# One transposing DMA for a pair's two halves instead of two

## What was changed

The two DMAs that turn a pair's halves become one over both (128 x 3584 fp16, 28 tiles), issued when the low half is ready; the two of a context chunk become one in the same way, and it is issued ahead of the fourth pair's. Buffers, sizes and layouts stay. Each pair has one semaphore in place of two.

```diff
+        P_pair = [Pall[:, b * 4 * ROWS:(b + 1) * 4 * ROWS] for b in range(2)]
...
-            def turn_ctx(c, s):
-                sp.wait_ge((ctxhi_ready, ctxlo_ready)[s], c + 1)
-                sp.dma_start_transpose(tiles_of(ctxT[c % 2][s]), ctx_part[s].bitcast(U16)
-                                       ).then_inc(ctx_turned[c % 2], 16)
-
-            def turn_hi(t):
-                sp.wait_ge(phi_ready, t + 1)
+            def turn_ctx(c):
+                sp.wait_ge(ctxlo_ready, c + 1)
+                sp.dma_start_transpose(tiles_of(ctxT_pair[c % 2]), ctx_all.bitcast(U16)).then_inc(ctx_turned[c % 2], 16)
+
+            def turn_pair(t):
+                sp.wait_ge(plo_ready, t + 1)
                 skip_first(sp, pv_done, t - 1)
-                sp.dma_start_transpose(tiles_of(PT[t % 2][0]), P_part[t % 2][0].bitcast(U16)
-                                       ).then_inc(hi_turned[t % 2], 16)
-
-            def turn_lo(t):
-                sp.wait_ge(plo_ready, t + 1)
-                sp.dma_start_transpose(tiles_of(PT[t % 2][1]), P_part[t % 2][1].bitcast(U16)
-                                       ).then_inc(lo_turned[t % 2], 16)
-
-            turn_ctx(0, 0)
-            turn_ctx(0, 1)
+                sp.dma_start_transpose(tiles_of(PT_pair[t % 2]), P_pair[t % 2].bitcast(U16)).then_inc(turned[t % 2], 16)
+
+            turn_ctx(0)
...
-                    turn_hi(t)
                     if i + 1 < NC and k == SPLIT_AT:
-                        turn_ctx(i + 1, 0)
-                    turn_lo(t)
-                    if i + 1 < NC and k == SPLIT_AT:
-                        turn_ctx(i + 1, 1)
+                        turn_ctx(i + 1)
+                    turn_pair(t)
...
-                    skip_first(pool, lo_turned[b], i * (8 * HP) + k // 2 * 16)
+                    skip_first(pool, turned[b], i * (8 * HP) + k // 2 * 16)
                     pool.tensor_tensor(P_part[b][1], P32[b], P_part[b][0], ALU.subtract).then_inc(plo_ready, 1)
...
-                    skip_first(act, hi_turned[b], i * (8 * HP) + k // 2 * 16)
+                    skip_first(act, turned[b], i * (8 * HP) + k // 2 * 16)
                     nc.scalar.copy(P_part[b][0], P32[b]).then_inc(phi_ready, 1)
...
-                pe.wait_ge(hi_turned[b], i * (8 * HP) + (k // 2 * 16 + 16))
-                pe.wait_ge(lo_turned[b], i * (8 * HP) + (k // 2 * 16 + 16))
+                pe.wait_ge(turned[b], i * (8 * HP) + (k // 2 * 16 + 16))
```

More of the change, by code:

```diff
@@ L110, in perceiver_layer @@
         ctxT_all = part(2 * 2 * KH * ROWS // 2).bitcast(F16)
+        ctxT_pair = [ctxT_all[:, a * 2 * KH * ROWS:(a + 1) * 2 * KH * ROWS] for a in range(2)]
         ctxT = [[ctxT_all[:, (2 * a + s) * KH * ROWS:(2 * a + s + 1) * KH * ROWS] for s in range(2)] for a in range(2)]
@@ L126, in perceiver_layer @@
         PT_all = part(2 * 2 * ROWS).bitcast(F16)
+        PT_pair = [PT_all[:, b * 4 * ROWS:(b + 1) * 4 * ROWS] for b in range(2)]
         PT = [[PT_all[:, (2 * b + s) * 2 * ROWS:(2 * b + s + 1) * 2 * ROWS] for s in range(2)] for b in range(2)]
@@ L273, in perceiver_layer @@
         plo_ready = sem("plo_ready")
-        hi_turned = [sem(f"hi_turned{b}") for b in range(2)]
-        lo_turned = [sem(f"lo_turned{b}") for b in range(2)]
+        turned = [sem(f"turned{b}") for b in range(2)]
         pv_done = sem("pv_done")
@@ L421, in load_tail @@
                 if k == 0:
-                    sp.wait_ge(ctx_turned[(NC - 1) % 2], 16 * NC)
+                    sp.wait_ge(ctx_turned[(NC - 1) % 2], 8 * NC)
                 for r in (2 * k, 2 * k + 1):
@@ L1058, in _ @@
             pe.wait_ge(wlo_ready, 1)
-            pe.wait_ge(ctx_turned[0], 32)
+            pe.wait_ge(ctx_turned[0], 16)
             for n in range(4):
@@ L1134, in block_ @@
                         if p == 0:
-                            pe.wait_ge(ctx_turned[c], i * 16 + (32 + 16 * par))
+                            pe.wait_ge(ctx_turned[c], i * 8 + (16 + 8 * par))
                         for half in range(2):
```

## The program it belongs to

```python
def _L0_xattn_ref(x, context, Wq, Wk, Wv, Wo):
    # 16 heads of 64; x is 128 x 256, context is 12544 x 256
    q = (x @ Wq).reshape(B, L, H, DH).transpose(0, 2, 1, 3)
    k = (context @ Wk).reshape(B, R, H, DH).transpose(0, 2, 1, 3)
    v = (context @ Wv).reshape(B, R, H, DH).transpose(0, 2, 1, 3)
    scores = jnp.einsum('bhld,bhrd->bhlr', q, k) * SCALE
    attn = jax.nn.softmax(scores, axis=-1)
    out = jnp.einsum('bhlr,bhrd->bhld', attn, v)
    return out.transpose(0, 2, 1, 3).reshape(B, L, INNER) @ Wo
...
x = x + _L0_xattn_ref(_layernorm(x), ctx_1024, Wq, Wk, Wv, Wo)
```

## Baseline

| | before |
|---|---|
| median of 3 runs | 960.26 us (959.25 to 961.62) |
| profiled execution | 965.26 us, span 963.5 us |
| PE busy | 893.9 us (93%) |
| ACT, DVE, POOL busy | 714.5, 632.0, 575.1 us |
| DMA queue 1 | 501858 packets, 167.70 MB, 86.2% of 16 engines |
| chain that ended last | PE 64%, ACT 10%, issue 10%, DMA 6%, DVE 5%, POOL 5% |
| of it, DMA late_mem<-Pall | 5% |
| DMA issues late_mem<-Pall | 224, 4.3 us to landing |

### Profiler output for the unedited kernel

One profiled execution on the slowest core, in us unless ns is written; L12 is line 12 of the kernel. 1 busy time (PEld: TensorE's weight loads), 2 busy tenths in 40 slices (PEclk: granted clock), 3 DMA queues, 4 the chain that ended last, 5 costly groups with the idle time before them and its releaser, 6 DMA issues.

```text
span 963.5 us, 24619 instructions
## 1 busy us (share of the span) xinstructions
PE 893.9 (93%) x9284; PEld 502.7 (52%) x9284; DVE 632.0 (66%) x1342; ACT 714.5 (74%) x976; POOL 575.1 (60%) x379
## 2 busy tenths in 40 slices
PE   4699999999999999999999999999999999976688
PEld 3245555555555555555555545555555555555534
DVE  6666767666676676676767767677676776762642
ACT  4587878887788878887788877888778878773432
POOL 2096676855768567586675866758667585562000
PEclk9799999999999999999999999999999999997579
DMA  7069899897998979989599794987959889889997
GB/s 250 1 116 211 160 177 194 150 196 140 174 197 145 200 141 192 188 144 203 106 200 148 134 191 89 207 148 131 199 98 203 143 149 147 161 147 290 395 311 248
DMA packets 501954, 169.15 MB, mean 176 GB/s; under 512 B 461393, under 2 KB 492898, under 8 KB 501858
## 3 DMA queue, kind: packets, MB, share of 16 engines
q1 hardware_dynamic: 501858, 167.70, 86.2%
HBM read 51.92 MB, written 0.13 MB: 54 GB/s over the span
## 4 chain that ended last, share of the span: by engine, by line
PE 64%; ACT 10%; issue 10%; DMA 6%; DVE 5%; POOL 5%; ACTq 0%; DVEq 0%; POOLq 0%; SPq 0%
PE pair L1017 63%; ACT late_mem L600 7%; DMA late_mem<-Pall 5%; POOL Pall L523 4%; ACT Vall L568 1%; POOL late_mem L514 1%; DVE columns L768 1%; DVE Vall L794 1%; DMA late_mem<-in_ctx_dram 1%; PE pair L1261 0%; DVE pair L840 0%; DVE pair L843 0%; ACT late_mem L563 0%; ACT late_mem L558 0%; POOL columns L497 0%
## 5 line engine op out<-in xcount | busy, mean ns | idle before, releaser
L523 POOL TENSOR_TENSOR Pall<-late_mem,Pall 128x1792 f16<-128x1792 f32 x112 | 401.7, 3587 | 235.8 <-ACT Pall L630 122.0
L1017 PE MATMUL pair<-late_mem 128*128 128x448 f16 (+1 forms) x2520 | 531.9, 367 | 10.7 <-DVE late_mem L783 10.3
L1017 PEld LDWEIGHTS pair<-late_mem 128*128 128x128 f16 x2520 | 238.3, 99 | 288.3 <-issue 26.6
L794 DVE SCALAR_TENSOR_TENSOR Vall<-pair,Vall 128x512 f16<-128x512 f32 x196 | 129.0, 687 | 210.4 <-ACT Vall L568 210.4
L600 ACT ACTIVATE late_mem<-pair,negmax,columns 128x896 f32<-128x896 f32 x224 | 233.2, 1096 | 3.7 <-DVE negmax L848 3.4
L563 ACT ACTIVATE late_mem<-pair 128x448 f16<-128x448 f32 x222 | 120.5, 543 | 136.2 <-PE pair L1017 134.9
L630 ACT CAST Pall<-late_mem 128x1792 f16<-128x1792 f32 x112 | 191.1, 1706 | 0.1
L1017 PEld LDWEIGHTS pair<-Vall,late_mem 128*128 128x128 f16 x4704 | 156.4, 98 | 40.0 <-issue 17.7
L1017 PE MATMUL pair<-late_mem,qT 64*128 64x448 f16 (+1 forms) x1408 | 159.5, 365 | 13.5 <-issue 8.1
L1017 PE MATMUL pair<-Vall,late_mem 128*128 128x65 f16 (+1 forms) x4704 | 160.9, 193 | 10.1 <-DMA late_mem<-Pall 5.9
L840 DVE TENSOR_REDUCE pair<-pair 128x1 f32<-128x896 f32 x112 | 122.9, 1097 | 41.8 <-PE pair L1017 41.7
(11 more groups left out here) (170 smaller groups left out, 382.1 us busy)
## 6 DMA issues: line engine op xcount, KB each, us to landing
late_mem<-in_L_ffn_w_dram SPq DMA_DIRECT2D x32, 512.0 KB, 8.4
late_mem<-in_ctx_dram SPq DMA_DIRECT2D x14, 896.0 KB, 6.2
early<-in_L_ffn_w_dram SPq DMA_DIRECT2D x20, 512.0 KB, 5.2
late_mem<-Pall SPq DMA_TRANSPOSE x224, 4.3
Vall<-in_L_ffn_w_dram SPq DMA_DIRECT2D x4, 512.0 KB, 8.8
Pall<-in_L_ffn_w_dram SPq DMA_DIRECT2D x3, 512.0 KB, 11.1
early<-in_L_xattn_Wk_dram SPq DMA_DIRECT2D x1, 1024.0 KB, 7.3
early<-in_L_xattn_Wq_dram SPq DMA_DIRECT2D x1, 1024.0 KB, 9.2
```

The lines of the kernel that those rows point to most:

```text
L523: pool.tensor_tensor(P_part[b][1], P32[b], P_part[b][0], ALU.subtract).then_inc(plo_ready, 1)
L794: v.scalar_tensor_tensor(value_at(V_lo, half, j, DH), projected(at), KV_SCALE, value_at(V_hi, half, j, DH), ALU.mult, ALU.subtract).then_i ...
L1017: return pe.matmul(out_, lhsT, rhs, start=start, stop=stop, skip_group_check=True)
```

## On the chip

Slower: a run takes 6.0% more time than it did.

The changed kernel took 1018.73 us (median of 5 runs, 1013.46 to 1019.94) beside 960.27 us of the kernel before on the same chip: 1.0599 times as long, 95% interval 1.0575 to 1.0622, so 58 us slower. The profiled execution is the shortest of the five: 1013.46 us, its span 1011.7 us at a mean granted clock of 0.954; the other four took 1018.66 to 1019.94 us at 0.948 to 0.950. The profiled execution of the kernel before, 965.26 us, is on the contrary slower than its median, so the two traces differ by 48.2 us and not by 58.

The account below looks back on a forecast made before the run. The prediction took TensorE to set the pace, about 7.5 us per pair: 27 us in second pairs plus 1 us for first chunk and last pairs, less 2 us elsewhere, made 26 us more, so 986 us (971 to 1005).

Parts of the forecast that it names:

- Where it would hurt, and by how much there: Second pair of each chunk: 2.1 us more on TensorE's path; ordinary pairs, with 7.5 us from issue to use, lose nothing.
- the 27 us forecast: Second pairs: 13 chunks times 2.1 us of later landing, all of it added to TensorE's path.
- the 6.4 us assumed: A fused pair's landing after issue, taken between 5.8 us (only issue doubles) and 8.6 us (all doubles), against 4.3 us.
- What a pause costs: TensorE across the kernel: second-pair waits added as 27 us, small waits elsewhere shrinking by about 2 us during the pauses.
- The end: The last pairs: together with the first context chunk, turned only after its low half, perhaps 1 us more.
- The other side: Busy DMA queues: pairs land within 4 us, the 8.2 us of waits shrink, time near 956 us; chance of faster 0.05.

## Looking back

### Why the prediction was wrong

The main cause: in the kernel before, the high half of a pair's probabilities was turned while GpSimd was still at work on what stands ahead of the low half (in the second pair of a chunk it went out 7.9 us earlier). The fused DMA starts after the subtraction and lands 6.4 us after its issue instead of 4.3 us, and the second pair of a chunk, whose subtraction comes late because GpSimd scales the next chunk ahead of it, has no time to spare. TensorE's idle time there went from 0.54 us to about 2.6 us a chunk, and its waits for these DMAs over 13 chunks from 5.9 us to 35.9 us. With two DMAs kept, but both issued after the subtraction, the kernel took 1016.32 us, as slow as the fused one (1018.73 us, and 1015.13 us when run again); with only the pairs fused it took 1016.93 us. The waits are only half of the 48.2 us between the two traces: slower matmuls behind them, and the end of the attention, make up most of the rest.

- **Where it would hurt, and by how much there.** The prediction said: no loss in ordinary pairs, 2.1 us more in the second pair of each chunk, a pair landing after 6.4 us. The waits came out at 2.37 to 2.64 us in 12 of 13 chunks, and TensorE's idle time in the second pairs at 31.0 us against 6.6 us before: 24.4 us more for the 27 us forecast. With the scaling moved behind the subtraction this wait went, and the changed kernel fell to 989.18 us. So the place and the mechanism were right. That the median landing is exactly the 6.4 us assumed is in part luck: the working gave 5.8 to 8.6 us, and 6.4 us was picked between them without a reason. The working also took all 12 waits for these DMAs in the trace before, 8.2 us, to be second pairs'; 11 of them are, with 5.9 us.
- **What a pause costs.** The step that failed: the sum took a pause of TensorE at its own length, and let 2 us be won back elsewhere by it. The runs showed the opposite. In the 13 chunks the same 7984 matmuls kept TensorE busy 10.5 us longer (754.21 to 764.68 us): behind six of the twelve pauses of 2.37 to 2.64 us the granted clock fell to 0.50, and 42 small matmuls took up to 2.48 us in place of 1.43 us. And nothing was won back: outside the second pairs TensorE's idle time grew by 6.3 us, 2.4 us of it at the loop's back edge. That the excess goes with the pause, and not with the late data, is shown by a run in which 14 matmuls that nobody needs were laid into the wait: 994.87 us, against 1015.13 us of the changed kernel beside it. Of its 20 us, 10.8 us are work that no longer runs slowly; 8.0 us are shorter pauses at the loop's back edge, and why those shortened is open.
- **The end.** The prediction gave the first context chunk and the last pairs 1 us. The first chunk cost 0.35 us. Behind the last scores there is nothing to cover the turning: the last product waited 3.60 us in place of 0.24 us and ran at half clock, a weight's load went out behind a pair's long issue and cost TensorE 2.1 us more, and the way to the linear attention took 8.9 us longer (47.81 against 38.95 us). This term was sized at a ninth of what it was. The trace before had a hint: one of its 12 waits, 2.29 us long, already stood there.
- **Waits at other pairs.** Of the 35.9 us, 4.9 us are waits of 0.2 to 2.0 us at other pairs than the second; the prediction had none there.
- **The fused context DMA.** The prediction did not cost its place on the queue. Alone, it makes the kernel before 10.8 us slower (971.75 us, ratio 1.0077 to 1.0135): its issue occupied the queue for 5.53 us in the chunk looked at, and the fourth pair's low half waited behind it. In the changed kernel that does not show (1016.93 us without it, 1015.13 and 1018.73 us with it).
- **The other side**, that larger transfers would use the queues better, did not come about. The DMA engines were under way for less of the time (78.6% of the span instead of 86.2%), but no pair landed sooner than 6.1 us after its issue.

Added up for the two traces: 24.4 us of longer waits in the second pair, 6.3 us of other idle time, 10.5 us of slower matmuls, 0.3 us at the start and 8.9 us at the end, less 2.1 us in the stages behind, are the 48.2 us, but for rounding. The medians differ by 10 us more. Half of that is the changed kernel: its traced execution is the mildest, and the other four took 5.2 to 6.5 us more at a clock of 0.948 to 0.950 instead of 0.954. The other half is the kernel before, whose traced execution (965.26 us) was 5.0 us slower than its median.

### What to carry to other kernels

Fusing two transfers whose inputs become ready at different times gives up the overlap of the earlier one: price it from the last input's readiness to the first use, at the place with the least slack, and at the end of the pipeline, where slack is nil. If a wait of a few microseconds appears on TensorE in a kernel that keeps it busy, look at the granted clock behind it and at the durations of the same matmuls, and add that to the wait. A long issue on a queue is also a delay for whatever stands behind it, even where its own result is needed much later: the context's issue of 5.53 us held back a low half by 3.2 us here.

### What the runs showed of the hardware

- A transposing DMA of 128 x 3584 fp16 from SBUF to SBUF kept the queue for 4.26 us (median) and landed after 6.4 us; one of half that size kept it 1.6 us (median; 2.1 us right behind another) and landed after 4.3 us. So doubling the size made the issue 2.7 us longer and the landing only 2.1 us later.
- Pauses of nearly the same length were followed by a granted clock of 0.50 or of 1.00: 2.61 us and a product of 2.48 us in one chunk, 2.61 us and 1.43 us in another.
- At the back edge of the loop over chunks TensorE is idle for 1.3 to 3.7 us, mostly with nothing in the trace to end it, in the kernel before and in the changed one, and the clock can fall behind that pause as well: 1.91 us and scores of 2.25 us instead of 1.31 us in the kernel before. With only the context fused, or with the wait filled, these pauses were shorter (at most 1.6 and 1.9 us), and no scores behind them were slow.
